# Leaving GpSimd's drain out of the close of four stages

## The edit

Four `Block`s are opened with `no_gpsimd_drain=True`. One of the four functions, `many_heads_attention`, runs twice, so five of the eleven closes change. In those, GpSimd's drain is left out: it goes from the last wait of its own program straight to the wait for the gather count and the release. The other four engines still drain, but the drain no longer counts up the gather semaphore; a separate semaphore instruction behind it does. The other six closes stay as they are, with GpSimd's drain. No compute instruction and no transfer is added, removed or moved on any engine, and all waits for the transfers' semaphores were there before.

```diff
@@ first_attention
-        block = ctx.enter_context(nc.Block())
+        block = ctx.enter_context(nc.Block(no_gpsimd_drain=True))
```

## The program it belongs to

```python
x = x + conv_attention(group_norm(x))          # one head, softmax over 1024 points
x = x + multi_scale_attention(group_norm(x))   # scales 1, 2 and 4, 8 heads of 16 each, fused by a 1x1 conv
t = tokens(x)
t = t + causal_attention(layer_norm(t))        # causal softmax attention, one head
t = t + moe16(layer_norm(t))                   # 16 experts, top 2, silu(x w1) * (x w2) then w3
t = t + graph_attention(layer_norm(t))         # 8 heads, a bias per column, taken from an edge list
t = t + moe8(layer_norm(t))                    # 8 experts, top 2, gelu
```

## The kernel as it stood

| | us |
|---|---|
| median of 3 runs | 1950.14 |
| lowest and highest run | 1949.3 and 1958.3 |
| the profiled execution | 1943.94 |
| its span, from first to last instruction | 1942.1 |
| PE busy in it | 1654.9 |
| DVE busy | 1331.3 |
| ACT busy | 991.6 |
| GpSimd busy | 331.6 |

### One profiled run, no edit

How to read it: one execution, slowest core, us unless ns; L and a number is a source line. 1 busy time by engine, 2 the same in 40 slices (tenths; PEclk the granted TensorE clock), 3 DMA queues, 4 the chain that set the end, 5 groups by cost and what they waited for, 6 DMA issues and landing times. The chain is left out here.

```text
span 1942.1 us, 29755 instructions
## 1 busy us (share of the span) xinstructions
PE 1654.9 (85%) x9244; PEld 857.4 (44%) x9244; DVE 1331.3 (69%) x2650; ACT 991.6 (51%) x1857; POOL 331.6 (17%) x329
## 2 busy tenths in 40 slices
PE   5999897899999998598875199846999999996898
PEld 3777443222222223475554188722222222235576
DVE  5763598888888867345777244457888888856665
ACT  2555233366766775004444076642567676775233
POOL 6020400100000001100034545540000000011000
PEclk9999998699999999699998599966899999996899
DMA  3260057025454310104000132139033233310000
GB/s 105 98 143 10 0 150 221 1 49 86 75 87 74 70 48 16 25 1 138 1 23 30 55 97 68 41 133 248 17 57 57 56 56 56 56 37 2 6 17 22
DMA packets 117113, 122.71 MB, mean 63 GB/s; under 512 B 24300, under 2 KB 90324, under 8 KB 115976
## 3 DMA queue, kind: packets, MB, share of 16 engines
q1 hardware_dynamic: 101598, 102.07, 23.3%
q0 software_dynamic: 15408, 19.31, 3.5%
HBM read 79.00 MB, written 41.84 MB: 62 GB/s over the span
## 5 line engine op out<-in xcount | busy, mean ns | idle before, releaser
L944 DVE TENSOR_REDUCE heads_mx<-scales_n_bank 128x1 f32<-128x1024 f32 (+2 forms) x280 | 324.3, 1196 | 60.4 <-PE scales_n_bank L810 59.0
L925 ACT ACTIVATE heads_prob<-scales_t_bank 128x512 f32<-128x512 f32 x512 | 264.5, 603 | 140.2 <-PE scales_t_bank L829 140.2
L944 DVE TENSOR_REDUCE heads_mx<-edge_n_bank 128x1 f32<-128x1024 f32 x256 | 301.4, 1219 | 50.1 <-PE edge_n_bank L810 48.7
L925 ACT ACTIVATE heads_prob<-edge_t_bank 128x512 f32<-128x512 f32 x512 | 264.4, 603 | 133.2 <-PE edge_t_bank L829 133.1
L810 PE MATMUL scales_n_bank<-scale_ks,scale_qs 96*128 96x512 bf16 (+2 forms) x608 | 177.2, 382 | 27.5 <-DVE heads_mx L944 14.2
L810 PE MATMUL edge_n_bank<-edge_ks,edge_qs 99*128 99x512 bf16 x512 | 163.9, 404 | 23.8 <-PEq L43 12.8
L829 PE MATMUL scales_t_bank<-scale_qs,scale_ks 99*128 99x512 bf16 (+2 forms) x608 | 169.0, 365 | 3.6 <-ACT heads_prob L925 3.5
L829 PE MATMUL edge_t_bank<-edge_qs,edge_ks 102*128 102x512 bf16 x512 | 154.8, 382 | 3.5 <-ACT heads_prob L925 3.5
L845 PE MATMUL edge_o_bank<-heads_prob,edge_vs 128*32 128x512 f32 x1024 | 136.4, 605 | 0.1
L845 PE MATMUL scales_o_bank<-heads_prob,scale_vs 128*32 128x512 f32 x1024 | 136.4, 605 | 0.0
L810 PEld LDWEIGHTS scales_n_bank<-scale_ks,scale_qs 96*128 96x128 bf16 (+1 forms) x608 | 46.3, 99 | 174.8 <-issue 98.3
(11 more groups left out here) (365 smaller groups left out, 2700.4 us busy)
## 6 DMA issues: line engine op xcount, KB each, us to landing
edges_text<-edges_targets SPq DMA_DIRECT2D x16, 512.0 KB, 3.6
scale_qs<-scale_q_parts SPq DMA_DIRECT2D x60, 128.0 KB, 4.8
scale_ks<-scale_k_parts SPq DMA_DIRECT2D x60, 128.0 KB, 6.5
heads_wide<-heads_inverse_d POOLq DMA_DIRECT2D x15, 512.0 KB, 10.8
edge_qs<-edge_q_parts SPq DMA_DIRECT2D x48, 128.0 KB, 4.9
edge_ks<-edge_k_parts SPq DMA_DIRECT2D x48, 128.0 KB, 7.4
routed_x<-attn_zeros SPq DMA_DIRECT2D x2, 2600.0 KB, 15.2
experts_xs<-routed_x SPq DMA_DIRECT2D x16, 325.0 KB, 4.4
```

Of the source, the lines that this page charges most:

```text
L925: act.activation(to[:], t_ps[score_bank(of, place, g)[0]][0:TN, 0:HP * CH], ACT.Exp, scale=scale).then_inc(exped, 1)
L944: dve.tensor_reduce(mx[:, u % UC:u % UC + G], scores, AX.X, ALU.max, negate=True).then_inc(first_used, 1)
```

## Timing with the edit

The edit saved 0.74% of the run time.

| | before | changed | 
|---|---|---|
| median of 9 runs | 1950.5 us | 1937.84 us |
| lowest and highest | 1947.96 and 1958.3 | 1931.13 and 1946.76 |
| the profiled execution | 1943.94 | 1935.45 |
| its span | 1942.1 | 1933.6 |

The ratio is 0.9926, with a 95% interval of 0.991 to 0.9942: 14.4 us less, between 11.3 and 17.6. The forecast was 15.0 us less. The median came out at 1937.84 where 1935.1 was forecast, 2.7 us above it.

A forecast was written before the change was run, and what follows sets the result against it. GpSimd's drains were taken to hold three barriers alone: 15.11 + 0.1 - 0.14 = 15.1 us, rounded to 15.0, off the median of 1950.14 gives 1935.1 us, range 1927 to 1944.

The forecast's parts named there:

- Three drains on the path, 15.11 us: Closes of scales, attend_and_route and routed_experts: GpSimd alone holds the barrier, so removing drains of 3.245, 5.284 and 6.580 us gains 15.11.
- 81 ns a transfer: GpSimd's drains: each goes through the transfers issued since the last drain, 81 ns apiece with 0.12 us left over.
- Two covered drains, nothing: Closes of first_attention and the edge attention, which DVE sets: removing GpSimd's drains gains nothing; without cover, 3.1 us.
- The separate semaphore instruction, 0.07 us at each of two closes: Closes DVE sets: the extra instruction behind its drain lies on the path, costing 0.14 us in all.
- The list left for the next drain: Transfers not gone through at the changed closes wait for the next drain that stays, all under cover: cost nothing.
- 144 x 0.081 = 11.7 us: norm_and_head_inputs: its drain goes through the 64 and 80 scatters left over, 11.7 us under 45.4 us of cover.
- a drain that ends near 1307 less 15: norm_and_head_inputs, changed profile: its GpSimd drain ends near 1307 less 15 us rather than with the memset, and stays hidden.
- The clock, no difference: PE at the lower clock behind the barriers, fusion and routed_experts: no difference taken; up to 1.9 + 3.4 = 5.3 us either way.
- one of the signs that the prediction itself had named: The forecast is wrong if PE's lower clock lasts longer in the three stages that follow the barriers.
- Payment at GpSimd's next instruction: Rival, chance 0.07: the add of line 1369 behind routed_experts pays the list's 11.7 us, coming 7.9 us late; 1943.0 us.
- Nothing changed: Rival, chance 0.04: the option does not remove the time, or GpSimd must wait anyway; the median stays at 1950.
- The list that is too long: Rival, chance 0.03: 144 entries overfill the list, so the last 16 scatters of line 2291 must make room; 2085 us.

The follow-up runs named there:

- the single closes: Kernel before, GpSimd's drain left out at the scales, attend_and_route or routed_experts alone, or at both closes DVE sets: ratios 0.9981, 0.9976, 0.9961, 1.0011.
- early_drains: Kernel before, all closes' drains kept, GpSimd drains added earlier in the scales, attend_and_route and routed_experts: ratio 0.9928.
- mid_drain: Changed kernel plus one GpSimd drain in routed_experts before tile 20's scatter: that drain took 6.92 us; profile only, no ratio.
- next_start: Changed kernel plus one GpSimd drain at the start of routed_experts: that drain took 5.27 us; profile only, no ratio.
- uncovered_drain: Changed kernel plus one GpSimd drain at the start of norm_and_head_inputs, where the first add waits for it: ratio 0.9947 against the kernel before.
- last_alone: GpSimd's drain left out at ten of the eleven closes, kept only at gelu_experts: ratio 0.9929 against the kernel before.

## Afterwards

### Why the prediction was right, and where it was not

- **Three drains on the path, 15.11 us: right.** GpSimd now goes from its last instruction to the barrier in 0.2 us at all three, and the single closes gave 3.7, 4.7 and 7.6 us for 3.2, 5.3 and 6.6. What the two ends of the bound left open, that the time is spent elsewhere, did not happen.
- **81 ns a transfer: right,** and shown by early_drains at 16 and 10 transfers (an empty list took 53 ns there, less than the line's 0.12 us), by mid_drain at 84 and 60, and by next_start at 64.
- **Two covered drains, nothing: right** within an interval of about 4 us either way; for those alone the profile is the better witness, DVE comes last at both closes.
- **The separate semaphore instruction, 0.07 us at each of two closes: right.** In first_attention 34 ns passed from the end of DVE's drain to GpSimd's next semaphore instruction before, and 107 ns in the changed kernel; at the close of the edge attention 35 and 101. That is 0.07 and 0.07 us.
- **The list left for the next drain: half right.** The 8, 39 and 28 were gone through in the drains that the prediction named: 3245 ns in fuse_and_norm instead of 40, 0.67 and 2.3 us more in the two others. The step that failed is "144 x 0.081 = 11.7 us" in norm_and_head_inputs. The drain there went on for 6.61 us behind the last memset, 80 entries; 64 had left without a drain:

```profile
L43 POOLq DRAIN  x1: 13582/13582/13582, 1279.3 to 1279.3; - x1
```

```profile
L485 POOL MEMSET edge_ks<- x1: 3507/3507/3507, 1282.7 to 1282.7; 6x4096 f32 x1
```

It lay under 45 us of cover, so the sum did not notice. Without the cover, in uncovered_drain, it took 6.6 us and put the add off by 4.7, where 144 entries would have taken 11.8 and put it off by some 10. The prediction's sign for this step, a drain that ends near 1307 less 15, seems met, at 1292.85, but by luck: the memset ended 5.7 us later than 15 us of gain would have had it in this execution, and the list was 5.1 us shorter.
- **The clock, no difference: the term that was mis-sized.** The bound for the fusion was 1.9 us, from a stretch twice as long; in the profile of the changed kernel the stretch was three times as long and the stage took 4.0 us more. That is one of the signs that the prediction itself had named for being wrong, and it was seen in four of seven profiles with the barrier 3 us earlier, in which the fusion was almost 2 us longer on average. Behind the barrier of attend_and_route it went the other way: the lower clock ended 12.1 to 12.2 us after it in the four kernels that keep that drain and 9.3 to 10.8 in the nine in which the barrier opened earlier, with no clear effect on the length of routed_experts. The forecast of 15.0 lies above the 14.4 of the change and the 13.9 of the single closes; with intervals of some 3 us this can't be told from nothing, and that the forecast came so near with a term of up to 4 us left out is in part luck.
- **The rivals.** Payment at GpSimd's next instruction falls: the add of line 1369 starts 3.8 us after its barrier. Nothing changed falls. The Trainium skill's 12 ns a drain ("VectorE: DVE Perf Modes", section "The DRAIN you can't avoid") is given there for drains of the preamble and postamble, and is no price for GpSimd's at a close: with an empty list these took 34 to 53 ns here, and far more behind transfers. The list that is too long falls with last_alone: 219 transfers under one drain, no scatter slower.

### What to carry to other kernels

Look up GpSimd's drain under the barrier's line and ask at each close who came last; if it was GpSimd and it had issued n transfers since its last drain, the drain is worth 0.12 + 0.081 n us, by the line measured here. It was left out here only where GpSimd had already waited for the semaphores of its transfers, and where its last results had been waited for too; that this is enough in another kernel has to be worked out there. It can also be put earlier, under a wait that is long enough: the one over the scales in early_drains was not quite, and 1.7 us of 3.2 came back. A drain that is skipped is paid for in part by the next one that stays, so see that this one is covered.

### What the runs showed of the hardware

- GpSimd's drain behind n transfers whose data had landed took 770 ns for 8, 2340 for 28, 3245 for 39, 5284 for 64 and 6580 for 80, whatever their size, and 6907 for 84 in the midst of routed_experts.
- With no drain between, entries leave that list: 80 were left of 144, and by the same line some 63 of 219, while none had left of 84.
- The 129th transfer that GpSimd issued in an execution took 1.69 us instead of 0.97, in all fourteen profiles. So did the 135th, but in the two kernels with drains added inside routed_experts it did not: in mid_drain it took 0.97, and in early_drains the 134th took 1.54. What happens there is open.
- GpSimd's drain records also hold the wait for its work in flight: 7.0 us behind the two memsets of norm_and_head_inputs with an empty list, 15.3 to 15.6 us behind 16 scatters in early_drains.
- The attention over the scales took between 468.7 and 481.4 us in fourteen profiles, though the kernels differ there in little. last_alone's profiled execution is 10.2 us longer than the changed kernel's, and 10.7 us longer in this stage. The granted clock differs with it: PE was at the lower level for 79 to 87 us of the stage in the four profiles of 477.7 us and more, for 58 to 76 us in the ten of 474.7 and less. Which is the cause of the other is open.
